# Expert passes of a mixture-of-experts and attention kernel: a queue's columns split 384 + 256 instead of 320 + 320, and the down products reordered

## What was changed

The two parts of a queue become 384 and 256 columns (three tiles and two). The down products of a queue's tiles 0, 1 and 2 are made behind its own products 5, 6 and 7, those of tiles 3 and 4 behind products 1 and 2 of the next queue; before, all five were made behind products 2 to 6 of the next queue (in the last queue of a pass, behind products 0 to 6, and three tiles at the end; now two). VectorE brings a tile out in the same step in which TensorE makes it, before one step later.

```diff
@@ -41,7 +41,6 @@
 CAP = int(BATCH * SEQ / E * 1.25)
 SLOTS = E * CAP
 CT = CAP // P
-HALF = CAP // 2
 FT = F // P
 TAPS = 4
 PAD = TAPS - 1
@@ -713,7 +712,7 @@
         factor = None if raw else sb("factor", [P, TOPK * E, CT])
         xhi, xlo = ([sb(f"x{n}{i}", [P, CAP], F32R) for i in range(2)] for n in ("hi", "lo"))
         whi, wlo = ([sb(f"w{n}{i}", [P, 2, F], F32R) for i in range(2)] for n in ("hi", "lo"))
-        sg = [sb(f"sg{i}", [P, HALF]) for i in range(2)]
+        sg = [sb(f"sg{i}", [P, OPEN_TILES * P]) for i in range(2)]
         hid = [sb(f"hid{i}", [P, FT, CAP]) for i in range(2)]
         NR = 4
         rows = [sb(f"rows{i}", [P, CT, D]) for i in range(NR)]
@@ -731,16 +730,18 @@
         stored = [[sem(f"stored{i}") for i in range(NR)], k.delivered] if raw else k.stored
         first = k.first if raw else [sem(f"opened{i}") for i in range(2)]
         FIRST_PART = OPEN_TILES * P
+        part_of = lambda n: slice(FIRST_PART, CAP) if n >= FT else slice(0, FIRST_PART)
+        wide = lambda n: part_of(n).stop - part_of(n).start
         queued = k.queued[0 if raw else 1]
         block = ctx.enter_context(nc.Block(no_gpsimd_drain=True))
         NQ = TOPK * E
         NB = 2 * FT
-        DOWN_AT = (2, 3, 4, 5, 6)
+        OWN_AT = (5, 6, 7)
+        REST_DOWN_AT = (1, 2)
         ROWS_AT = lambda q: (2, 4) if q else (6, 7)
         TURN_AT = lambda q: 1 if q else 5
         REST_AT = 1
         SPLIT_AT = (3, 5)
-        EVAC_AT = (3, 4, 5, 6, 7)
         LAST = NQ - 1
         LINE_PARTS = 4
         LINED = E if raw else 1
@@ -777,6 +778,13 @@
 
         def down_bank(tile):
             return po[:, tile % 2, 0:P]
+
+        def tile_at(q, n):
+            if n in OWN_AT:
+                return CT * q + OWN_AT.index(n)
+            if q and n in REST_DOWN_AT:
+                return CT * (q - 1) + OPEN_TILES + REST_DOWN_AT.index(n)
+            return None
 
         def numbered(q):
             return sum(p // E in BY_TOKEN for p in range(q + 1))
@@ -874,9 +882,9 @@
                 q, s = divmod(tile, CT)
                 par = q % 2
                 if s == 0:
-                    pe.wait_ge(hidden, NB * q + (NB if q < LAST else FT))
+                    pe.wait_ge(hidden, NB * q + FT)
                     behind(pe, dgot[par], 16 * (q // 2))
-                if q == LAST and s == 2:
+                if s == OPEN_TILES:
                     pe.wait_ge(hidden, NB * q + NB)
                 behind(pe, rready, tile - 1)
                 for f in range(FT):
@@ -886,12 +894,12 @@
 
             def gate_up(q, n):
                 par = q % 2
-                c, f = divmod(n, FT)
+                f = n % FT
                 behind(pe, hidden, NB * q + n - 1)
-                cols = slice(c * HALF, c * HALF + HALF)
+                cols = part_of(n)
                 fs = slice(f * P, f * P + P)
                 for i, bank in enumerate((pg, pu)):
-                    out = bank[n % 2][:, 0:HALF]
+                    out = bank[n % 2][:, 0:wide(n)]
                     pe.matmul(out, whi[par][:, i, fs], xlo[par][:, cols], start=True, stop=False)
                     pe.matmul(out, wlo[par][:, i, fs], xhi[par][:, cols], start=False, stop=False)
                     pe.matmul(out, whi[par][:, i, fs], xhi[par][:, cols], start=False, stop=True).then_inc(gued, 1)
@@ -911,11 +919,9 @@
                     if n == TURN_AT(q) and q + 1 < NQ:
                         turn(q + 1, 0)
                         turn(q + 1, 1)
-                    if q == LAST and n < CT + 2:
-                        down(CT * (LAST - 1) + n)
-                    elif q and q < LAST and n in DOWN_AT:
-                        down(CT * (q - 1) + DOWN_AT.index(n))
-            for s in range(2, CT):
+                    if tile_at(q, n) is not None:
+                        down(tile_at(q, n))
+            for s in range(OPEN_TILES, CT):
                 down(CT * LAST + s)
 
         @block.scalar
@@ -937,7 +943,7 @@
             for q in range(NQ):
                 for n in range(NB):
                     act.wait_ge(gued, 2 * (q * NB + n) + 1)
-                    act.activation(sg[n % 2][:], pg[n % 2][:, 0:HALF], ACT.Silu).then_inc(silued, 1)
+                    act.activation(sg[n % 2][:, 0:wide(n)], pg[n % 2][:, 0:wide(n)], ACT.Silu).then_inc(silued, 1)
                     if q + 1 < NQ and n in SPLIT_AT:
                         high(q + 1, SPLIT_AT.index(n))
                     if not q and n == REST_AT:
@@ -993,22 +999,20 @@
             low_rows(0, 0)
             for q in range(NQ):
                 for n in range(NB):
-                    c, f = divmod(n, FT)
+                    f = n % FT
                     dve.wait_ge(silued, q * NB + n + 1)
                     dve.wait_ge(gued, 2 * (q * NB + n) + 2)
-                    dve.tensor_tensor(hid[q % 2][:, f, c * HALF:c * HALF + HALF], sg[n % 2][:],
-                                      pu[n % 2][:, 0:HALF], ALU.mult).then_inc(hidden, 1)
-                    if q == LAST and n:
-                        evacuate(CT * (LAST - 1) + n - 1)
-                    elif q and q < LAST and n in EVAC_AT:
-                        evacuate(CT * (q - 1) + EVAC_AT.index(n))
+                    dve.tensor_tensor(hid[q % 2][:, f, part_of(n)], sg[n % 2][:, 0:wide(n)],
+                                      pu[n % 2][:, 0:wide(n)], ALU.mult).then_inc(hidden, 1)
                     if not q and n == REST_AT:
                         low_rows(0, 1)
                     if q + 1 < NQ and n in ROWS_AT(q):
                         low_rows(q + 1, ROWS_AT(q).index(n))
+                    if tile_at(q, n) is not None:
+                        evacuate(tile_at(q, n))
                     if q + 1 < NQ and n in SPLIT_AT:
                         low_weights(q + 1, SPLIT_AT.index(n))
-            for s in range(2, CT):
+            for s in range(OPEN_TILES, CT):
                 evacuate(CT * LAST + s)
 
         @block.gpsimd
```

## The program it belongs to

```python
x = x + 0.5 * ffn(layernorm(x), gate_w, wi_gate, wi_up, wo)
x = x + attn(layernorm(x), ...)
x = x + 0.5 * ffn(layernorm(x), gate_w, wi_gate, wi_up, wo)

# ffn, for k in range(2), with disp the (8, 640, 128) rows sent to each expert:
gate = silu(einsum('ecd,efd->ecf', disp, wi_gate))
up = einsum('ecd,efd->ecf', disp, wi_up)
expert_out = einsum('ecf,edf->ecd', gate * up, wo)
```

## Baseline

| | |
|---|---|
| time, median of 3 runs | 933.07 us (929.21 to 933.94) |
| time of the profiled execution | 932.87 us |
| its span | 931.1 us |
| TensorE busy | 845.9 us (91%) |
| VectorE busy | 549.2 us (59%) |
| ScalarE busy | 385.4 us (41%) |
| GpSimd busy | 479.7 us (52%) |
| TensorE busy, 740 to 900 us (second expert pass) | 160.00 of 160.00 us, granted clock 1.00 |
| TensorE busy, 150 to 235 us (first expert pass) | 85.00 of 85.00 us, granted clock 1.00 |

### Its profile

One profiled execution on the slowest core, in us unless ns is written; L12 is line 12 of the kernel. 1 busy time (PEld: TensorE's weight loads), 2 busy tenths in 40 slices (PEclk: granted clock), 3 DMA queues, 4 the chain that ended last, 5 costly groups with the idle time before them and its releaser, 6 DMA issues. The chain is left out here.

```text
span 931.1 us, 26108 instructions
## 1 busy us (share of the span) xinstructions
PE 845.9 (91%) x10839; PEld 745.9 (80%) x10839; DVE 549.2 (59%) x1689; ACT 385.4 (41%) x800; POOL 479.7 (52%) x585
## 2 busy tenths in 40 slices
PE   8679999999967889999899799979877899999996
PEld 7559999999956666787678676867766799999996
DVE  5956655555455946666575835474473456565662
ACT  4434444444215332464436533642352444444441
POOL 1778899666610021682148624872245334446667
PEclk8689999999988899999999999998978899999998
DMA  9834776443140110012001310112012644334543
GB/s 308 156 109 113 260 241 218 126 130 104 47 130 1 26 37 12 4 32 56 8 8 32 89 41 15 34 31 66 27 46 76 217 153 154 125 123 111 112 76 36
DMA packets 75474, 85.96 MB, mean 92 GB/s; under 512 B 9767, under 2 KB 62163, under 8 KB 74332
## 3 DMA queue, kind: packets, MB, share of 16 engines
q1 hardware_dynamic: 61148, 63.74, 22.9%
q0 software_dynamic: 14208, 20.55, 9.4%
HBM read 46.70 MB, written 34.01 MB: 87 GB/s over the span
## 5 line engine op out<-in xcount | busy, mean ns | idle before, releaser
L999 DVE TENSOR_TENSOR e_hid<-e_sg,e_pu 128x320 f32<-128x320 f32 x256 | 124.8, 488 | 157.8 <-ACT e_sg L940 153.2
L940 ACT ACTIVATE e_sg<-e_pg 128x320 f32<-128x320 f32 x256 | 112.0, 438 | 208.1 <-PE e_pg L897 207.8
L282 POOL DMA_INDIRECT queue<-wide_rows,slot x64 | 65.9, 1030 | 70.4 <-DVE slot L478 19.2
L895 PE MATMUL e_pg<-e_xlo,e_whi 128*128 128x320 f32 x256 | 96.2, 376 | 0.8 <-DVE e_xlo L962 0.8
L883 PE MATMUL e_po<-e_expert,e_hid 128*128 128x128 f32 x640 | 83.7, 275 | 1.3 <-DVE e_hid L999 1.3
L883 PE MATMUL e_po<-expert,e_hid 128*128 128x128 f32 x640 | 84.2, 274 | 0.0
L883 PEld LDWEIGHTS e_po<-e_expert,e_hid 128*128 128x128 f32 x640 | 79.9, 191 | 1.8 <-DVE e_hid L999 1.8
L883 PEld LDWEIGHTS e_po<-expert,e_hid 128*128 128x128 f32 x640 | 80.3, 191 | 0.1
L896 PE MATMUL e_pg<-e_xhi,e_wlo 128*128 128x320 f32 x256 | 79.5, 311 | 0.0
L897 PE MATMUL e_pu<-e_xhi,e_whi 128*128 128x320 f32 x256 | 79.5, 310 | 0.0
L897 PE MATMUL e_pg<-e_xhi,e_whi 128*128 128x320 f32 x256 | 79.4, 310 | 0.0
(11 more groups left out here) (361 smaller groups left out, 2122.0 us busy)
## 6 DMA issues: line engine op xcount, KB each, us to landing
expert<-wexp_in SPq DMA_DIRECT2D x14, 512.0 KB, 4.3
e_expert<-wexp_in SPq DMA_DIRECT2D x14, 512.0 KB, 5.6
line<-blank SPq DMA_DIRECT2D x3, 1310.0 KB
e_xs<-queue SPq DMA_DIRECT2D x12, 327.5 KB, 5.1
e_xs<-line SPq DMA_DIRECT2D x6, 647.5 KB, 6.2
expert<-wexp_in SPq DMA_DIRECT2D x14, 256.0 KB, 2.7
e_expert<-wexp_in SPq DMA_DIRECT2D x14, 256.0 KB, 2.7
queue<-blank SPq DMA_DIRECT2D x2, 1310.0 KB, 9.2
```

Source lines behind the costliest of these rows:

```text
L282: pool.indirect_dma_start(io.queue, bass.IndirectOffsetOnAxis(ap=k.slot[:, j, 1:2], axis=0), k.xn[:, j, :], None, bounds_check=SLOTS - 1, ...
L895: pe.matmul(out, whi[par][:, i, fs], xlo[par][:, cols], start=True, stop=False)
L940: act.activation(sg[n % 2][:], pg[n % 2][:, 0:HALF], ACT.Silu).then_inc(silued, 1)
L999: dve.tensor_tensor(hid[q % 2][:, f, c * HALF:c * HALF + HALF], sg[n % 2][:], pu[n % 2][:, 0:HALF], ALU.mult).then_inc(hidden, 1)
```

## Forecast, written ahead of the run

TensorE was taken to bound both expert passes. Fewer changes of work (-2.5 us), a new wait (+5) and the ends of the passes (-2.8) summed to about nothing: 932.4 us, range 928 to 937 us.

## Timing with the edit

New time over old: 1.0042, so close to no change.

The kernel with the change takes 937.55 us (median of 34 runs, 933.24 to 941.3), the kernel before in the same comparison 933.95 us (34 runs). The ratio is 1.0042, with a 95% interval of 1.003 to 1.0055: slower by 2.8 to 5.1 us. The profiled execution took 935.0 us with a span of 933.2 us.

The account below looks back on a forecast made before the run.

Parts of the forecast that it names:

- The wait: Product 5 of each queue waits for product 3's multiply: 0.13 us, perhaps 0.2 with restart; 4 to 6 us over 30 queues.
- The 2.5 us back: Five instead of six products a queue follow a down product or transposes, 0.08 us each: 2.5 us saved over 30 queues.
- The ends of the passes: A down product covers TensorE's last wait and GpSimd is fed sooner: 1.8 us saved in the second pass, about 1 in the first.
- Proportional matmuls: Expert products take time proportional to columns: six matmuls take 1.06 us at 384 and 0.70 at 256, the same sum.
- its strongest way to slower: Small products not proportional, or ScalarE and VectorE late in a queue's narrow half: 0.2 us more a queue, 938.5 us; slower 0.10.

Follow-up runs that it names:

- the split alone: The kernel before with parts of 384 and 256 columns, its down products left behind products 2 to 6 of the next queue: 933.81 us, ratio 0.9996.

## Afterwards

### Why the prediction was wrong

The main cause: the new order puts products 3 and 4 of each queue back to back with no down product behind either, so TensorE reaches product 5 before VectorE has finished the multiply of product 3, whose bank it needs. TensorE stands for 0.16 us and loses another 0.11 us at the restart, 0.27 us in each of the 30 queues where the order before had no such wait, about 8 us in all. With one down product moved between products 3 and 4, the wait was gone and the kernel took 0.9947 of the time before; with nothing moved and that multiply shortened from 0.55 to 0.29 us, it took 0.9964. The change as made took 1.0042, that is 937.55 us; forecast were 932.4 us, with 928 to 937 us as the range. (The forecast's own sum, -0.3 us from the 933.07 us of three runs, gives 932.8 us, not 932.4. A factor of 1.0042 on 933.07 us would have been 937.0 us: 0.55 us above the range is little, but the terms below were off by ten times that.)

Two terms of the sum failed, by about the same amount: the wait was sized too small, and the gain from fewer changes of work doesn't exist.

**The wait: right in kind and place, too small.** The forecast took the release at 1.97 us after product 3's start and the natural start of product 5 at 1.84 us, and so gave 0.13 us, "perhaps 0.2 us with the restart", 4 to 6 us in all, 5 us in the sum. Measured: release at 2.00 us (868.11 to 870.11), natural start at 1.84 us, so 0.16 us, and another 0.11 us for the restart, where the forecast had 0.07 us. The restart is the part that was mis-sized most: the first matmul behind a wait is 0.23 us from the next, while 0.118 us is usual for 256 columns. Over 30 queues 0.27 us are 8.1 us; the 14 queues of the second pass in the table of the result are 3.5 us longer, 0.25 us each, which makes 7.5 us. The term is 7.5 to 8.1 us instead of 5 us.

**The 2.5 us back: a gain that is not there.** The forecast counted products that follow a down product or transposes, six before and five after, and gave 0.08 us for each. It left out that the transposes are now followed by a down product, and that this costs the same: 0.54 us to the next start where it was 0.46 us. Counted as changes from one kind of matmul to another, both orders have six. This term is nothing. With the wait gone (the down product behind product 3), a queue takes 12.07 us, just what it took before, 12.07.

**The ends of the passes: right, but the first queues were not looked at.** The forecast gave 2.8 us for TensorE's last wait, one tile less at the end and GpSimd's tail. From a pass's last queue to TensorE's end it is 17.07 us before and 13.79 us after in the second pass, and 17.04 against 13.78 us in the first: 3.3 us less in each, of which 2.43 us are three down products (0.81 us each) made earlier. That leaves 1.7 us for both passes, or 2.2 us without the wait for product 3's multiply that these two queues hold too. GpSimd's last store starts 3.74 us after TensorE's last matmul, before 4.14 us: 0.4 us. So the forecast's 2.8 us measured about 2.6 us.

The three down products now stand in the pass's first queue, and there they did not cost 2.43 us. In the second pass it is 2.79 us from the first queue's later transposes to the next queue's first product before, and 4.57 us after. So 0.65 us of them went into time in which TensorE had stood idle ahead of the next queue, where the trace names VectorE's split of that queue's rows:

```profile
736.95 0.39 PE L895 MATMUL e_pg<-e_xlo,e_whi 128*128 128x320 f32 x1 [0.32 <-DVE e_xlo L962]
```

In the first pass the same stretch is 3.56 us before and 4.63 us after, but the 3.56 us can't be read as idle time. In the profile of the kernel before, the granted clock was 0.50 (the lower of its two levels, 1.2 GHz) between 70 and 72 us, behind a wait of TensorE of 2.8 us for a DMA, and the matmuls stand 0.27 us apart instead of 0.147:

```profile
70.55 0.47 PE L895 MATMUL e_pg<-e_xlo,e_whi 128*128 128x320 f32 x1
70.82 0.47 PE L896 MATMUL e_pg<-e_xhi,e_wlo 128*128 128x320 f32 x1
```

If it had taken the 2.79 us that it took in the second pass, at a granted clock of 1.00, 2.43 - 1.84 = 0.6 us would be saved here, and not 2.43 - 1.07 = 1.36 us; this is an estimate. The profile of the split alone has the lower clock at this place too, the three with the new order have not, and with one profile of each it is not shown whether the order has a part in it. The opposite happened in the second pass's first queue: in the profile after, the granted clock was 0.50 from 728 to 729 us, and the first product took 1.92 us, before 0.95 us. Neither is in the sum below. The forecast did not look at the first queues, which gave about 1.2 us.

**Proportional matmuls: right.** Six matmuls take 1.04 us with 384 columns and 0.71 us with 256, the forecast had 1.06 and 0.70; the split alone came out at 0.9996 of the time before.

**The sum.** The wait +7.5 to +8.1 us, the changes of kind 0, the ends of the passes -2.6 us, the first queues -1.2 us: +3.7 to +4.3 us, where the medians differ by 3.6 us and the ratio says 3.9 us (2.8 to 5.1). With the wait gone and the rest the same, -3.8 us is left; the ratio of 0.9947 says -4.9 us (-7.4 to -2.4), which agrees, but is too wide to prove the terms one by one. The forecast had -2.5 +5 -2.8. That ScalarE or VectorE would fall behind in the narrow half, its strongest way to slower, did not happen: but for one event in the profile, products 6 and 7 start on time.

### What to carry to other kernels

When two banks alternate, each product's slack is the TensorE work between it and the one two places on. Add that work up for every position of the new order, against start to release of the widest part, not only for the average: here one position of eight was 0.16 us short, and that cost more than the reordering gained at the start and the end of both passes. Filler work (here 0.81 us a tile) belongs at the place with the least slack, and the choice is one constant. Count a short wait with its restart, and count every change of the kind of work, also between two kinds of filler; and look for the wait in the weight-load rows, since matmul rows hide a gap this short.

### What the runs showed of the hardware

- A TensorE wait of 0.16 us cost 0.27 us. The first matmul after it was 0.23 us from the second (0.118 us is usual for that shape), much as after a down product (0.20 us).
- The distance of two starts of these split matmuls was 0.118 us at 256 columns, 0.147 us at 320 and 0.174 us at 384, at a granted clock of 1.00: some 0.44 ns for each further column, which leaves about 6 ns that don't grow with the columns. The Trainium skill (TensorE: Matmul & The Clock Gate, "Back-to-back issue gap") gives N / 2.4 + 2.5 ns for an isolated gap, which for 384 columns makes an estimate of 162.5 ns. The trace's 174 ns is some 7% more, and the measurement decides.
- At a granted clock of 0.50 the same 320-column matmuls stood 0.27 us apart (70.55 and 70.82 us in the profile before) instead of 0.147 us.
- In the first pass of the kernel after, one of VectorE's weight subtracts took 2.23 us where 0.68 us is the median, while GpSimd was in a subtract of its own. The timeline, all engines:

```profile
102.16 2.23 DVE L960 TENSOR_TENSOR e_wlo<-expert,e_whi 128x512 fp32r<-128x512 f32 x1
102.81 1.02 POOL L205 TENSOR_TENSOR tap_lo<-wtap,tap_hi 128x384 fp32r<-128x384 f32 x1
...
104.31 0.41 DVE L1005 TENSOR_TENSOR e_hid<-e_sg,e_pu 128x256 f32<-128x256 f32 x1
...
104.77 0.39 PE L903 MATMUL e_pg<-e_xlo,e_whi 128*128 128x256 f32 x1 [0.60 <-DVE e_hid L1005]
```

  Product 6 of that queue waited 0.60 us for the multiply behind it, and the queue took 13.23 us instead of 12.3. The kernel before has a weight subtract of 2.14 us too, beside another GpSimd instruction on tiles in SBUF, of 1.01 us. That GpSimd's subtract is the cause was not tried here; the Trainium skill (SBUF — State Buffer, "Who interferes with whom") says that a VectorE instruction with two SBUF inputs contends with a GpSimd instruction that reads SBUF, and these rows agree with it in kind. Not explained is the size: the subtract is 1.55 us longer than usual, GpSimd's lasts 1.02 us. It is one event of about 0.9 us in this profile.
